# A rotary attention whose first tiles are projected and rotated beside the last pairs of the feed-forward stage ahead of it

**Trace summary.** The page is one execution under the profiler, slowest core; times in us unless marked ns, Lnnn a source line. Parts: engine busy times, 40 slices in busy tenths (PEclk is TensorE's granted clock), DMA queues, the critical chain, the costliest instruction groups (busy, mean ns, idle before and its releaser), DMA issues. The chain is left out here.

```text
span 1217.4 us, 19888 instructions
## 1 busy us (share of the span) xinstructions
PE 1020.5 (84%) x6123; PEld 595.3 (49%) x6123; DVE 958.1 (79%) x2438; ACT 651.9 (54%) x1083; POOL 512.7 (42%) x748
## 2 busy tenths in 40 slices
PE   6768989997888996575699999999999966688968
PEld 5356777754666875353322222222222234566756
DVE  5358999827999963896799999989999839878462
ACT  3534555523544553232437888987888941364443
POOL 1135544303555431356624455533537614603331
PEclk9979999998999998886559999999999987999979
DMA  6663322243333202000000000000011100000001
GB/s 177 149 186 114 107 70 70 73 135 104 104 108 100 70 1 65 0 1 1 0 1 19 1 18 19 19 35 19 18 52 53 36 24 1 1 1 1 1 1 36
DMA packets 53416, 60.53 MB, mean 50 GB/s; under 512 B 2091, under 2 KB 48083, under 8 KB 53333
## 3 DMA queue, kind: packets, MB, share of 16 engines
q1 hardware_dynamic: 53332, 59.51, 15.8%
HBM read 40.56 MB, written 18.94 MB: 49 GB/s over the span
## 5 line engine op out<-in xcount | busy, mean ns | idle before, releaser
L1950 DVE TENSOR_REDUCE BIG<-PS 128x1 f32<-128x512 f32 x512 | 319.3, 684 | 27.0 <-PE PS L991 25.5
L1447 ACT ACTIVATE MID<-PS 128x1024 f32<-128x1024 f32 x193 | 191.9, 1025 | 35.9 <-PE PS L1001 34.2
L2183 POOL TENSOR_TENSOR MID<-MID 128x256 f32<-128x256 f32 (+1 forms) x128 | 103.4, 810 | 239.8 <-ACT MID L1332 204.0
L991 PE MATMUL PS<-MID 64*128 64x512 bf16 x512 | 165.5, 404 | 6.8 <-DVE BIG L1950 2.7
L1329 ACT ACTIVATE MID<-BIG,GT 128x128 f32 (+13 forms) x112 | 81.1, 724 | 135.6 <-DVE MID L1745 135.1
L775 PE MATMUL PS<-BIG,XNT 128*128 (+4 forms) x384 | 150.9, 505 | 2.5 <-DVE BIG L1814 1.4
L804 PEld LDWEIGHTS PS<-BIG,MID 128*128 128x128 f32 x1152 | 141.9, 196 | 15.3 <-issue 8.4
L804 PE MATMUL PS<-BIG,MID 128*128 (+1 forms) x1152 | 144.9, 281 | 0.5 <-ACT MID L1346 0.3
L794 PE MATMUL PS<-CST,MID 128*128 128x128 f32 x576 | 89.6, 284 | 47.1 <-DVE MID L1777 46.2
L1001 PE MATMUL PS<-MID 64*128 64x512 bf16 x512 | 125.2, 386 | 2.8 <-ACT MID L1447 2.1
L991 PEld LDWEIGHTS PS<-MID 64*128 64x128 bf16 x512 | 38.3, 94 | 172.0 <-DVE BIG L1950 148.9
(11 more groups left out here) (303 smaller groups left out, 1943.7 us busy)
## 6 DMA issues: line engine op xcount, KB each, us to landing
skew<-MID SPq DMA_DIRECT2D x16, 1024.0 KB, 4.7
MID<-skew SPq DMA_DIRECT2D x16, 1024.0 KB, 5.5
BIG<-sums SPq DMA_DIRECT2D x2, 3584.0 KB, 28.2
MT<-in_L_ffn_up_weights SPq DMA_DIRECT2D x5, 512.0 KB, 3.9
NW<-in_L_ffn_down_weights SPq DMA_DIRECT2D x5, 512.0 KB, 3.7
NW<-in_L_ffn_up_weights SPq DMA_DIRECT2D x4, 512.0 KB, 3.6
MT<-in_L_ffn_down_weights SPq DMA_DIRECT2D x4, 512.0 KB, 3.5
skew<-CST SPq DMA_DIRECT2D x2, 512.0 KB, 4.4
```

What stands on the lines that cost most here:

```text
L991: mm(d_bank(D_AT[e]), Q1T[u % 2][rows, h // 2, P * i:P * i + P], KT[u % 2][rows, h // 2, BANK * c:BANK * c + BANK], start=True, stop=True) ...
L1447: nc.scalar.activation(PSLOT[n % NP], slot, ACT.Exp).then_inc(a_left, 1)
L1950: nc.vector.reduce_max(MX[:, u % 2, i, h, c:c + 1], d_bank(n), AX.X).then_inc(d_left, 1)
L2183: ptt(E[:, k, c:c + w], E[:, k, c:c + w], WN[:, T % 2, bass.ds(h, 1), 256 - w:256].rearrange("p o s -> p (o s)"), ALU.mult).then_inc(ew_re ...
```

**Starting point.**

| what | value |
|---|---|
| median of three runs | 1220.67 us |
| the profiled execution, its own time | 1219.19 us |
| its span in the trace | 1217.4 us |
| PE / DVE / ACT / POOL busy | 1020.5 / 958.1 / 651.9 / 512.7 us |
| pairs 0 to 6 of the feed-forward stage added, VectorE | by 554.34 us |
| transposes for the layer norm of stage 3, TensorE | 560.85 to 571.89 us |
| eight rotations on VectorE | 573.89 to 587.58 us |
| 512 row maxima on VectorE, first to last | 605.57 to 957 us |
| DVE busy of that stretch of 351.43 us | 328.48 us |
| granted TensorE clock, 560.75 to 605.57 us | 0.56, then 0.59 |
| one rotation and split of a tile on GpSimd | 630.18 to 636.62 us |

**Reference program.**

```python
x = x + attn_a(layernorm(x))
x = x + ffn(layernorm(x))          # stage 2: quantise, gate and up, silu, quantise, down
x = x + attn_b(layernorm(x))       # stage 3: the rotary attention
x = x + ffn(layernorm(x))          # stage 4, and four more stages

def attn_b(x, Wq, Wkv, Wout, bout):          # 16 heads of 8 values
    q, kv = split(x @ Wq), split(x @ Wkv)
    q, kv = apply_rotary(freqs, q) * SCALE, apply_rotary(freqs, kv)   # t*cos + rotate_half(t)*sin
    attn = softmax(einsum('bmd,bnd->bmn', q, kv), axis=-1)
    return einsum('bij,bjd->bid', attn, kv) @ Wout + bout
```

**Change tried.** In the feed-forward stage, TensorE transposes the first two groups of four normalised tiles after pair 6 and projects tiles 0 to 3; VectorE rotates these before the last residual addition, and tiles 4 and 5 between the statistics and the application of the last layer norm. The rest is projected in an order mixed with the transposes of groups 2 and 3. VectorE splits only head group 0 of batch 0 (a quarter of what it split at once before), then head group 1; GpSimd splits groups 2 and 3, each in one step. The fills of `QST` and `KST` are cut in three, and the addition of the output bias and the batch 1 tiles (two to a unit's half now) come later on GpSimd. The butterfly factors are placed anew.

```diff
-POOL_FACTORS = {2: 1, 4: 1, 6: 1, 7: 1, 8: 1, 9: 1, 10: 1, 11: 1, 12: 1, 13: 2, 14: 3, 15: 3}
+POOL_FACTORS = {6: 1, 7: 2, 8: 2, 9: 2, 10: 2, 11: 2, 12: 2, 13: 2, 14: 1, 15: 1}
...
 # TensorE, in the feed-forward loop over p
+                    if f == 0 and p == NT // 2 + 1:
+                        for T in (2, 3):
+                            project(T)
                     if p >= 2:
                         down(p - 2)
+                    if f == 0 and p == NT // 2:
+                        pe.wait_ge(h_ready, NT // 2)
+                        for g in range(2):
+                            ln_transposes(2, g, 2 + g, XN)
+                        for T in (0, 1):
+                            project(T)
...
 # TensorE, rotary attention
-                for g in range(NG):
-                    if g > 0:
-                        pe.wait_ge(xt_ready[2], g)
-                    ln_transposes(2, g, 7, XN)
...
-                pe.wait_ge(xt_ready[2], NG)
-                project(range(NT))
+                for T in (4, 5):
+                    project(T)
+                ln_transposes(2, 2, 4, XN)
+                for T in range(6, NI + 4):
+                    project(T)
+                ln_transposes(2, 3, 5, XN)
+                for T in range(NI + 4, NT):
+                    project(T)
...
 # TensorE, the keys' transposes
-                            pe.wait_ge(parts_ready[0], 2)
-                            if b == 1:
-                                pe.wait_ge(parts_ready[1], 1)
+                            if u == 0:
+                                pe.wait_ge(parts_first, 2)
+                            elif u == 1:
+                                pe.wait_ge(parts_second, 1)
+                            else:
+                                pe.wait_ge(parts_pool, min(u - 1, 3))
...
 # VectorE, feed-forward
+                        elif f == 0:
+                            layer_norm_start(2, 3)
+                            for T in (4, 5):
+                                rotate(T)
+                            dve.wait_ge(rs_ready, rs_count(2, 3))
+                            dve.wait_ge(xn_ready[2], 3 * GROUP)
+                            norm_apply(2, 3)
...
                 for p in pending:
+                    if f == 0 and p == NT // 2 - 1:
+                        dve.wait_ge(b_load, 32 + 80)
+                        for T in range(4):
+                            rotate(T)
                     add_residual(p)
...
 # VectorE, rotary attention
-                for T in range(NI):
+                for T in (6, 7):
                     rotate(T)
                 dve.wait_ge(qk_ready, NI)
-                src = stack_source(0)
-                round_part = lambda k, t: nc.vector.tensor_copy(PT[k], t).then_inc(part_done, 1)
-                round_part(0, src)
-                dve.wait_ge(part_done, 1)
-                link(tt(REST, src, PT[0], ALU.subtract))
-                round_part(1, REST)
...
+                def parts(g):
+                    n = 3 * g
+                    nc.vector.tensor_copy(stack_part(0, g), stack_source(g)).then_inc(part_done, 1)
+                    dve.wait_ge(part_done, n + 1)
+                    link(tt(stack_rest(), stack_source(g), stack_part(0, g), ALU.subtract))
+                    nc.vector.tensor_copy(stack_part(1, g), stack_rest()).then_inc(part_done, 1)
...
+                parts(0)
                 for n, part in enumerate(KPART):
-                    last = nc.vector.tensor_copy(stack_dest(KST, 0, n), stack_piece(part, 1))
-                last.then_inc(parts_ready[0], 1)
+                    last = nc.vector.tensor_copy(stack_dest(KST, 0, n), stack_piece(part, 0, 1))
+                last.then_inc(parts_first, 1)
+                parts(1)
+                for q, (stack, of) in enumerate(((QST, QPART), (KST, KPART))):
+                    for n, part in enumerate(of):
+                        last = nc.vector.tensor_copy(stack_dest(stack, 1, n), stack_piece(part, 1, q))
+                last.then_inc(parts_second, 1)
...
 # GpSimd, feed-forward
+                if f == 0:
+                    pool.wait_ge(values_done, 2 + NT * H)
+                    pads(slice(0, NI), slice(0, 2 * HG))
...
 # GpSimd, rotary attention
-                nc.gpsimd.memset(QST[:, :, :, MAXROW:SLOT], 0.0).then_inc(b_pad, 1)
-                nc.gpsimd.memset(KST[:, :, :, MAXROW + 3:SLOT], 0.0).then_inc(b_pad, 1)
-                nc.gpsimd.memset(KST[:, :, :, MAXROW:MAXROW + 3], 1.0).then_inc(b_pad, 1)
-                nc.gpsimd.memset(VG[:, :, :, :, DH + 1:32], 0.0)
+                pool.wait_ge(parts_second, 1)
+                nc.gpsimd.memset(VG[:, :, :, :, DH + 1:32], 0.0).then_inc(b_pad, 1)
...
-                for T in range(NI, NI + 2):
-                    rotate_and_split(T)
+                pads(slice(0, NI), slice(2 * HG, HB))
+                pool.wait_ge(qk_psum, NT)
+                pool.wait_ge(b_pad, 8)
+                split_group(2)
                 max_rows(0)
                 done = 0
                 for n in range(1, NU * NC):
-                    if n + NI + 1 < NT:
-                        rotate_and_split(n + NI + 1)
+                    if n == 1:
+                        split_group(3)
+                        pads(slice(NI, NT), slice(0, HB))
+                        pool.wait_ge(b_pad, 11)
+                        add_bias()
+                    if 2 <= n < 6:
+                        for T in range(NI + 2 * (n - 2), NI + 2 * (n - 1)):
+                            rotate_and_split(T)
```

More of the change, by code:

```diff
@@ L341, in build, with qk_bank @@
         stack = lambda lo: MID[:, lo:lo + 1024].bitcast(BF16).rearrange("p (r s) -> p r s", r=2)
-        QK_BANK = [6, 7, 0, 1]
+        def qk_bank(T):
+            return T % 4 if T < NI else (6, 7, 0, 1)[T % 4]
         KT = [stack(3072), stack(4096)]
@@ L361, in build @@
         nm_ready = sem("nm_ready")
-        parts_ready = [sem("parts_ready0"), sem("parts_ready1")]
+        parts_first = sem("parts_first")
+        parts_second = sem("parts_second")
+        parts_pool = sem("parts_pool")
         vg_ready = sem("vg_ready")
@@ L374, in build, with stack_source, stack_rest, stack_part @@
         bo_psum = sem("bo_psum")
[L376 to L384, removed]
+        def stack_source(g):
+            heads = QK[:, 0:NI, :].rearrange("p t (q c) -> p t q c", q=2)
+            return heads[:, :, :, HG * DH * g:HG * DH * (g + 1)]
+        def stack_rest():
+            return REST[:, 0:2 * NI * HG * DH].rearrange("p (t q c) -> p t q c", t=NI, q=2)
+        def stack_part(part, g):
+            w = 2 * NI * HG * DH
+            return PT[part][:, w * g:w * g + w].rearrange("p (t q c) -> p t q c", t=NI, q=2)
+        def stack_piece(part, g, q):
+            return stack_part(part, g)[:, :, q].rearrange("p t (h d) -> p t h d", h=HG)
+        def stack_dest(stack, g, n):
+            return stack[:, 0:NI, HG * g:HG * g + HG, DH * n:DH * n + DH]
         def attn_plan():
@@ L836, in _, with project @@
                     attend(b * NI + i)
+            def project(T):
+                pe.wait_ge(xt_ready[2], T // GROUP + 1)
+                if T == 0:
+                    pe.wait_ge(b_load, 32 + 80)
+                if T in (2, 3):
+                    pe.wait_ge(xt_ready[2], T - 1)
+                elif 4 <= T < NI:
+                    pe.wait_ge(qk_ready, T - 3)
+                elif T == NI:
+                    pe.wait_ge(x_ready[2], NT)
+                elif NI + 2 <= T < NI + 4:
+                    pe.wait_ge(qk_ready, T - NI + 3)
+                elif T >= NI + 4:
+                    pe.wait_ge(qk_raw, T - NI - 3)
+                mm(bank(qk_bank(T), 2 * D), XNT[:, P * T:P * T + P], BWQ, start=True, stop=True).then_inc(qk_psum, 1)
             def ffn(f):
@@ L935, in rotary_attention @@
                     return
-                pe.wait_ge(b_load, 32 + 80)
-                pe.wait_ge(x_ready[2], NT)
-                for g in range(NG):
-                    if g > 0:
-                        pe.wait_ge(xt_ready[2], g)
-                    ln_transposes(2, g, 7, XN)
[L943 to L950, removed]
-                pe.wait_ge(xt_ready[2], NG)
-                project(range(NT))
+                for T in (4, 5):
[6 more added lines that the diff above has]
+                    project(T)
                 for e in PLAN:
@@ L1404, in ffn @@
                             nc.scalar.copy(HQT[0:FCH[2], t, 2 * P:], bank(4 + t, 3 * P, FCH[2])[:, 2 * P:]).then_inc(ht_ready, 1)
+                    if f == 0 and p == NT // 2:
+                        for g in range(2):
+                            evac_xt(2, g, 2 + g)
                     if p % 2 == 1 and p // 2 + 1 < NG:
@@ L1416, in rotary_attention, with raw @@
                     return
-                for g in range(NG):
-                    evac_xt(2, g, 7)
-                for T in range(NI, NT):
+                def raw(T):
                     act.wait_ge(qk_psum, T + 1)
```

(92 more changed lines are left out.)

**Estimate beforehand.** VectorE's 512 row maxima were taken to bound the stretch after the change, so only their start counted: earlier rotations, layer norm, split and covered transposes bring it 24.5 us forward. 1220.7 - 24.5 gives 1196 us, range 1190 to 1203.

**Effect.** Run time went down by 2.3%.

| | before | changed |
|---|---|---|
| median | 1220.33 us (4 runs, 1219.46 to 1220.91) | 1192.84 us (4 runs, 1190.35 to 1194.3) |
| ratio | | 0.9773, 95% interval 0.9755 to 0.9791 |
| profiled execution, its own time / span | 1219.19 / 1217.4 us | 1193.36 / 1191.4 us |
| end of pair 6's addition to the first row maximum | 554.34 to 605.57: 51.2 us | 553.16 to 575.25: 22.1 us |
| first maximum to the last small reduction over the maxima | 605.57 to 957.72: 352.2 us | 575.25 to 927.64: 352.4 us |

The kernel became 27.5 us faster. All of the gain lies in the first of the three stretches, which became 29.1 us shorter. Another 1.2 us lay ahead of it in this execution, and about 4 us were lost again in the last one.

What follows compares the result with a forecast made beforehand.

Steps and rivals of the forecast that it cites:

- The maxima bound the stretch: After the change: VectorE's 512 row maxima of 684 ns stay as they are; only the first one's start, 605.57 us before, counts.
- The layer norm's application falls to 1.5 us: After the last residual addition: 1.5 us instead of 6.51, fills moved elsewhere; rotations end near 571 instead of 587.6, 16.6 saved.
- step 2: End of feed-forward: four rotations of about 5.5 us fill VectorE's 5.99 us gap; last residual addition slips from 560.33 to about 562.
- First maximum near 581: Start of the row maxima: near 581 instead of 605.57 us, 24.5 us earlier.
- The split takes 3.2 and the key copies 1.3 us: After the rotations: a quarter of the elements cuts 9.1 and 3.79 us to these; keys and queries ready near 575.5.
- The second split covers the transposes: Before the first maximum: VectorE's split of group 1, about 5.5 us, covers 5.05 us of idle time for transposes and evacuation.
- GpSimd keeps up: GpSimd's added work: two group splits of perhaps 8 us each, two 6.4 us tiles per 22 us step; it should keep up.
- The rival: First six steps: GpSimd's late maxima rows stall the plan 4 to 5 us each, ending at 1223; chance of slower 0.02.
- step 8: Rest of the kernel after the maxima: the tail stays as before, so only the earlier first maximum changes the time.

**Why the prediction came out right, and which term was too small.**

**The main cause** is that the first of the 512 row maxima, which bound VectorE from there on, started about 29 us earlier after the feed-forward stage's pair 6: 22.1 us behind it in place of 51.2. The maxima then took what they took before, 352.4 against 352.2 us. The 29.1 us have three parts, each told apart by undoing it in the changed kernel or doing it alone in the kernel before:

- *Rotations beside the end of the feed-forward stage*, 11.5 us by the two timelines: the wait of 3.24 us before the first rotation and 8.3 us for six of the eight, which now stand where VectorE had idled 5.99 us before the last addition and about 2 us before the layer norm's application. With the projections and rotations put back behind the last residual addition, the stretch grew by 11.9 us and the kernel took 1203.11 us in place of 1192.84.
- *The smaller split*, 6.8 us. With batch 0 split at once again, the kernel took 1199.07 us. The stretch grew by 7.5 us, but 0.7 of these came from a lower clock of TensorE ahead of the split, in code that was the same. A quarter of the elements is enough for the first unit, and the second quarter is split while TensorE and ScalarE turn the first.
- *GpSimd out of VectorE's way*, about 10.8 us. In the kernel before, four layer-norm operations took 6.51 us beside GpSimd's fills and one rotation's addition 3.16 us beside its bias addition; without these neighbours they take 1.11 and 0.42 us, 8.2 us less in all. With the fills and the bias addition moved alone into the kernel before, the stretch shrank by 8.2 us (fills between the quantisations) and 6.2 us (fills in GpSimd's idle time). The other 2.6 us are the whole split, which took 17.95 us to the first maximum beside GpSimd's next work and 15.37 us without it. With fills, bias addition and next work put back into the changed kernel, the stretch grew by 13.0 us, 0.6 of them again by the clock, and the kernel took 1204.78 us.

Together these are 29.1 us. The parts are not independent: what GpSimd costs depends on which of VectorE's operations stand beside it.

The third part bears on what the Trainium skill states in SBUF — State Buffer, section "Who interferes with whom": a VectorE operation in a two-port mode contends with any GpSimd operation, one with two SBUF inputs only with a GpSimd operation that reads SBUF, and "the other **fully blocks** (not throttle)". By that rule the traces agree: beside fills the layer norm's `tensor_scalar` was held (6.12 us for four) and a rotation's addition with two SBUF inputs was not (0.43 us); beside the bias addition, which reads SBUF, a subtraction with two SBUF inputs took 4.88 us in place of 0.69, until that addition ended. The row maxima, which read PSUM, took 684 ns before and 683 ns after, whatever GpSimd did.

The steps of the prediction:

1. *The maxima bound the stretch and only their start counts.* Right: 319.1 us busy in place of 319.3.
2. *Four rotations of about 5.5 us fill the gap, and the last residual addition slips from 560.3 to about 562, as two projections stand ahead of the last down products and fills run beside the rotations.* The rotations took 5.8 us (553.08 to 558.85). The prediction took its 5.5 from "eight took 13.7", of which half is 6.9; 5.5 is right only for rotations that nothing holds, and one of the eight was held for 2.7 us, which it didn't say. The slip missed: the addition came at 558.77, as soon as VectorE had done the fourth rotation, 5.61 us after pair 6's in place of 5.99. The down products were over at 557.55. They took 1.50 us in place of 2.90, at a granted clock of 1.00 (2.4 GHz) where it had been 0.50 (1.2 GHz), and this made room for the projections put in front. It was in part luck: the same code ran in three more executions, and in two of them the clock was 0.50 and 0.53 over the hidden transposes and the two projections behind them, the products took 1.60 and 1.78 us, and the addition came 6.3 us after pair 6's, 0.3 later than before and still not the 1.7 that was forecast.
3. *The layer norm's application falls to 1.5 us, and the rotations end near 571.* The fall was right (1.11 us). The rotations ended at 566.65. This is the largest term that was mis-sized: 16.6 us saved by the estimate, 20.9 measured (587.58 to 566.65). Of the 4.3 us between them, 1.2 came from ahead of the stretch, 2.0 from step 2, and the rest from the steps after the addition, each taken a little too long.
4. *The split takes 3.2 and the key copies 1.3 us.* 2.8 and 0.9 us. The estimate scaled 9.1 and 3.79 us, and these were lengths beside GpSimd's work: whole, but with GpSimd silent, they took 8.4 and 2.1 us. The prediction charged GpSimd with the layer norm's application alone, not with the split or the copies.
5. *The second split covers the transposes, in about 5.5 us.* The overlap was right: the wait fell from 5.05 to 0.37 us. Split, copies and wait took 4.9 us.
6. *First maximum near 581, 24.5 us earlier.* 575.25, so 30.3 us earlier. The miss of 5.8 us is the sum of steps 2 and 3 (4.3), 4 (0.8) and 5 (0.6).
7. *GpSimd keeps up.* Right: the two group splits took 7.8 us each, for which 8 were allowed, and it still waited 132.6 us in total for the maxima, and at the tightest of the 16 steps 2.06 us. The rival, late rows of maxima that give all back, did not occur.
8. *The rest of the kernel stays.* In the profiled execution it took 4.1 us more (263.8 against 259.7 us), which made the distance in span 26.0 us. The change doesn't force this: the same kernel run again took 259.7 us there, with a median of 1191.35 us, and in the three of eight traces with a longer rest (261.9 to 264.0 us), two of them with the code of the kernel before, the granted clock was 0.61 or 0.62 in one slice of 20 us where the others had 0.83 to 0.91. Why the clock fell in some executions stays open.

So the time of 1192.84 us lay within the range, 3.2 us under the estimate of 1196. That it lay so near is in part luck. In the profiled execution the first maximum came 5.8 us earlier than forecast, and the 4.1 us of step 8 hid most of that.

**What to carry to other kernels.**

Where one engine bounds a long stretch that doesn't change, look for what stands between it and the stage ahead: the idle gaps of that engine in the tail of the earlier stage, work done for all units at once of which the first unit needs a quarter, and a second engine's chores that hold it up. In the trace the last show as single operations several times longer than their like (6.51 us for four of 0.35 us each), with busy time and no wait beside them, and the held ones end with the neighbour's operation. An estimate scaled from such an operation takes the hold along: the whole split took 9.1 us beside GpSimd and 8.4 us without it, its copies 3.8 and 2.1. A chore has to move to where its own engine waits: the same fills gave back 2.4 us when they stood between quantisations.

**What the runs showed of the hardware.**

- A VectorE operation held by GpSimd is shown as busy, not as idle: 4.88 us for a subtraction of 0.69, ending at 577.55 just behind the bias addition that ran from 572.26 to 576.99.
- More work on TensorE can make its next work faster, but not surely. The array was busy for 1.58 of 5.60 us ahead of the last hidden transposes in the kernel before, and for 3.55 of 5.40 us in the changed one, and the twelve down products behind them took 2.90 us at a granted clock of 0.50 and 1.50 us at 1.00. In the two runs with the split or the fills put back, which had the same work there (3.58 of 5.50 us), the clock was again 0.50 and 0.53 over these transposes and the two projections behind them; it rose only at the down products, which took 1.60 and 1.78 us. The Trainium skill says in TensorE: Matmul & The Clock Gate, section "Part 1: The HAM clock gate (the "warmup" mystery)", that the clock is set by how busy the array has been; the kernel before and the changed one agree with this, and the other two show that equal work ahead did not give an equal clock.
- In three of eight executions the granted clock of one slice of 20 us was 0.61 or 0.62 in place of 0.83 to 0.91, and the part of the kernel in which it lies took 2.2 to 4.8 us longer. Two executions of one program differed in this way.
